# Context keys projected channel-major from a transposed copy of the context, and turned back by TensorE

## The diff under test

The host also hands over the context with channels on the partitions (a second input of the same size, 256 KB a pair, loaded beside the first), the last rows likewise, and the key bias as a column. PE projects a pair with the weights held still: one product, 128 key channels by 512 rows. The weights are negated at the start, so what follows makes minus the elu: ACT takes exp and then relu(1 - exp), DVE takes the min of that and the biased product in one pass. DVE then runs two batch statistics of 256 columns, which hold the mean and spread of the keys' even and odd columns; GpSimd turns them into the sums once per chunk (as sums over 128, hence HALF). Then four transposes on PE turn the keys back to row-major, and ACT copies them out for the product G. The column sums on PE, GpSimd's folds, ACT's square and the key bias product go away. The sign is taken back in the head mask.

```diff
             def load_pair(c, p):
                 wait(sp, "G_ps", i - 3)
+                sp.dma_start(CTXT[:, p % 4], ctx_t[bass.ds(i, 1)].rearrange("o c n -> (o c) n")).then_inc(
+                    sem(f"ctx_t_in{p % 4}"), 16)
                 sp.dma_start(CTX[:, p % 4], ...)
...
-            def ctx_T(c, p):
-                pe.wait_ge(sem(f"ctx_in{p % 4}"), 16 * (2 * c + p // 4 + 1))
-                wait(pe, "CT_sb", i)
-                transposes(p_CT, lambda j: CTX[:, p % 4, j // 2, j % 2, :], ident).then_inc(sem("CT_ps"), 1)
             def project_K(c, p):
-                pe.wait_ge(sem("CT_sb"), i + 1)
-                wait(pe, "K_sb", i - 1)
-                bias_mm(p_K[p % 2], BK)
-                for j in range(4):
-                    last = mm(p_K[p % 2][:, j * P:(j + 1) * P], CT[:, p % 2, j, :], w(WK), start=False,
-                              stop=True, skip_group_check=True)
-                last.then_inc(sem("K_ps"), 1)
+                pe.wait_ge(sem(f"ctx_t_in{p % 4}"), 16 * (2 * c + p // 4 + 1))
+                wait(pe, "KT", i - 1)
+                mm(p_K[p % 2][:, :], w(WK), CTXT[:, p % 4], start=True, stop=True).then_inc(sem("K_ps"), 1)
+            def turn_K(c, p):
+                pe.wait_ge(sem("KT"), i + 1)
+                wait(pe, "K_sb", i)
+                transposes(p_T, lambda j: KT[:, p % 2, j * P:(j + 1) * P], ident).then_inc(sem("T_ps"), 1)
...
             def make_scores(c, p):
-                pe.wait_ge(sem("K_fold"), i + 1)
-                for kind in range(2):
-                    for b in range(2):
-                        at = 256 + kind * CHUNK_B + 2 * p + b
-                        mm(p_S[:, at:at + 1], K_fold[:, p % 2, kind, b, :], ones_f[:, 0:1], start=True, stop=True)
...                                             (step, PE)
+                    if s >= 1:
+                        turn_K(c, s - 1)
                     project_K(c, s)
-                    if s < PAIRS - 1:
-                        ctx_T(c, s + 1)
+                    if s >= 2:
+                        make_scores(c, s - 2)
                     if s >= 1:
                         make_G(c, s - 1)
-                    if s >= 2:
-                        make_scores(c, s - 2)
...                                             (ACT)
-            def copy_CT(c, p): ...
-            def square_K(c, p): ...
+            def copy_K(c, p):
+                act.wait_ge(sem("T_ps"), i + 1)
+                wait(act, "G_ps", i - 1)
+                copy(K[:, p % 2].rearrange("p b j d -> p (b j d)"), p_T[:, :]).then_inc(sem("K_sb"), 1)
             def exp_K(c, p):
-                A(E_K[:, p % 2], p_K[p % 2][:, :], ACT.Exp).then_inc(sem("K_exp"), 1)
+                A(E_K[:, p % 2], p_K[p % 2][:, :], ACT.Exp, bias=col(C_BK), scale=-1.0).then_inc(sem("K_exp"), 1)
+                act.wait_ge(sem("K_exp"), i + 1)
+                A(E_K[:, p % 2], E_K[:, p % 2], ACT.Relu, bias=ones_f[:, 0:1], scale=-1.0).then_inc(sem("K_cap"), 1)
...                                             (step, ACT)
+                    if s >= 1:
+                        copy_K(c, s - 1)
                     exp_K(c, s)
-                        copy_CT(c, s + 1)
-                        square_K(c, s - 1)
                         copy_G(c, s - 1)
...                                             (DVE)
             def make_K(c, p):
-                elu("K_em1", i + 1, E_K[:, p % 2], p_K[p % 2][:, :],
-                    K[:, p % 2].rearrange("p b j d -> p (b j d)"), "K_sb")
+                ve_.wait_ge(sem("K_cap"), i + 1)
+                wait(ve_, "T_ps", i - 1)
+                STT(KT[:, p % 2], p_K[p % 2][:, :], minus_bk[:, 0:1], E_K[:, p % 2], ALU.add,
+                    ALU.min).then_inc(sem("KT"), 1)
+            def sum_K(c, p):
+                ve_.wait_ge(sem("KT"), i + 1)
+                for b in range(2):
+                    last = v.bn_stats(k_stats[:, 2 * p + b, :], KT[:, p % 2, 2 * b * P:2 * (b + 1) * P])
+                last.then_inc(sem("k_stats"), 1)
...                                             (POOL)
-            def fold_K(c, p): ...               # two adds of 128x256 per pair
+            def sum_k(c): ...                   # seven adds and products of at most 128x32 per chunk
```

More of the change, by code:

```diff
@@ L34, with perceiver_kernel @@
 W_PARTS = (WQ, WO, W_COLS)
[L36 to L41, removed]
+(C_BV, C_G1, C_B1, C_G2, C_B2, C_MK, C_MV, C_MR, C_DECAY, C_FIRST, C_CMK, C_CMR, C_CLIPX, C_CLIPD, C_BK) = range(15)
+N_COLS = 15
+BQ, BO = range(2)
+HALF = 128.0
+SETUP_V = {name: n + 1 for n, name in enumerate((
+    "consts", "minus_WK", "bias_parts", "bv_diag", "left_neg", "left_KT", "left_K", "left_parts", "bv_mask"))}
+SETUP_A = {name: n + 1 for n, name in enumerate(("decay_exp", "clip_exp", "left_exp", "left_cap"))}
+def perceiver_kernel(nc, x, ctx, ctx_t, left_t, weights, columns, biases, out):
     x_v = x.rearrange("(c q) s d -> c (q s) d", c=CHUNKS).rearrange("c (j p) d -> c p j d", p=P)
@@ L97, in perceiver_kernel @@
         ones3 = sb("ones3", [3, P], BF16)
[L98 to L101, removed]
+        bias_in = setup_buf((2, D))[0:1]
+        bias_left = setup_buf((2, D))[0:1]
+        bias_parts = setup_buf((3, 2, D), BF16)[0:1]
+        bias_rows = sb("bias_rows", [3, 2, D], BF16)
         ident = W[:, IDENT:IDENT + P]
@@ L111, in perceiver_kernel @@
         left_T = setup_buf((P,))
-        left_e = setup_buf((D,))
+        left_e = setup_buf((B,))
+        left_neg = setup_buf((B,))
         left_K = setup_buf((D,))
@@ L132, in perceiver_kernel @@
         CTX = sb("CTX", [P, 4, 2, 2, D])
-        CT = sb("CT", [P, 2, 4, P])
-        E_K = sb("E_K", [P, 2, 4 * D])
+        CTXT = sb("CTXT", [P, 4, 4 * P])
+        E_K = sb("E_K", [P, 2, 4 * P])
+        KT = sb("KT", [P, 2, 4 * P])
         K = sb("K", [P, 2, 2, 2, D])
-        K_sq = sb("K_sq", [P, 2, 2, D])
-        K_fold = sb("K_fold", [P, 2, 2, 2, D])
+        minus_bk = sb("minus_bk", [P, 1])
+        k_stats = sb("k_stats", [P, CHUNK_B, 6])
+        k_means = k_stats[:, :, :].rearrange("p b (h n) -> p b h n", n=3)[:, :, :, 1]
+        k_spread = k_stats[:, :, :].rearrange("p b (h n) -> p b h n", n=3)[:, :, :, 2]
+        k_mean_sq = sb("k_mean_sq", [P, CHUNK_B, 2])
+        k_var = sb("k_var", [P, CHUNK_B, 2])
         G = sb("G", [P, 2, 2, D])
@@ L225, in perceiver_kernel @@
         hq_v = [k_flat[:, 0:TOK], k_flat[:, TOK:2 * TOK], E_K[:, 0], E_K[:, 1]]
-        hq_w = CT[:, :, :, :].rearrange("p k j d -> p (k j d)").bitcast(BF16)[:, 0:4 * TOK].rearrange(
+        hq_w = KT[:, :, :].rearrange("p k n -> p (k n)").bitcast(BF16)[:, 0:4 * TOK].rearrange(
             "p (k t) -> p k t", k=4)
-        p_CT, p_K0, p_K1, p_G, p_S, p_0, p_1, p_2 = (
-            bank(n) for n in ("p_CT", "p_K0", "p_K1", "p_G", "p_S", "p_0", "p_1", "p_2"))
+        p_T, p_K0, p_K1, p_G, p_S, p_0, p_1, p_2 = (
+            bank(n) for n in ("p_T", "p_K0", "p_K1", "p_G", "p_S", "p_0", "p_1", "p_2"))
         p_K = [p_K0, p_K1]
-        ZQ_BANK, GATE_BANK, UP_BANK = [p_CT, p_S], [p_K0, p_K1, p_G], [p_0, p_1, p_2]
+        ZQ_BANK, GATE_BANK, UP_BANK = [p_T, p_S], [p_K0, p_K1, p_G], [p_0, p_1, p_2]
         CK_BANK, MIX_BANK = [p_2, p_0, p_2, p_0], p_1
-        DRAIN_CK_BANK, DRAIN_MIX_BANK = [p_CT, p_G, p_S, p_K0], p_K1
+        DRAIN_CK_BANK, DRAIN_MIX_BANK = [p_T, p_G, p_S, p_K0], p_K1
         LAST = CHUNKS - 1
@@ L271, in _ @@
             sp.dma_start(bias_in[:, :, :], biases).then_inc(sem("biases_in"), 16)
+            sp.dma_start(left_T[:, :], left_t).then_inc(sem("left_T_in"), 16)
+            sp.dma_start(COL[:, :], columns).then_inc(sem("columns_in"), 16)
             sp.dma_start(left_in[:, :], ctx[:, N_CTX - 1, :]).then_inc(sem("left_in"), 16)
@@ L312, in _ @@
             load_pair(0, 0)
-            sp.dma_start(COL[:, :], columns).then_inc(sem("columns_in"), 16)
             load_weights(1)
-            sp.wait_ge(sem("bias_parts"), 1)
+            sp.wait_ge(sem("setup_v"), SETUP_V["bias_parts"])
             sp.dma_start(bias_rows[:, :, :], bias_parts[:, :, :, :]).then_inc(sem("bias_rows"), 16)
@@ L550, in step @@
                 for s in range(PAIRS):
+                    if s >= 1:
+                        turn_K(c, s - 1)
+                    if s == 0 and first:
+                        turn_K(k, PAIRS - 1)
                     project_K(c, s)
-                    if s < PAIRS - 1:
-                        ctx_T(c, s + 1)
-                    elif more:
-                        ctx_T(c + 1, 0)
+                    if s >= 2:
+                        make_scores(c, s - 2)
+                    if s < 2 and first:
+                        make_scores(k, PAIRS - 2 + s)
                     if s >= 1:
@@ L559, in step @@
                         make_G(k, PAIRS - 1)
-                    if s >= 2:
-                        make_scores(c, s - 2)
-                    if s < 2 and first:
-                        make_scores(k, PAIRS - 2 + s)
```

(112 more changed lines are left out.)

39 lines of the change are left out of this document (16 added, 23 removed).

## The computation

```python
# x: (128, 32, 128)   ctx: (128, 257, 128)   H = 16 heads of d = 8
q = elu(heads(layernorm(x) @ Wq.T + bq))
k = elu(heads(ctx @ Wk.T + bk))                # (B, H, 257, 8)
v = heads(ctx @ Wv.T + bv)
k = k / (norm(k, axis=2) * sqrt(32))           # norm over the context rows, per channel
q = q / (norm(q, axis=3) * sqrt(d))
scores = einsum('bhsd,bhse->bhde', k, v)       # linear attention: d x d per head
x = x + einsum('bhsd,bhde->bhse', q, scores) @ Wo.T + bo
x = x + rwkv_block(layernorm(x))               # time mix with a scan over the 32 tokens, channel mix
x = x + quantised_ffn(layernorm(x))            # fake-quantised gate, up and down products
```

## Baseline

| | |
|---|---|
| time of the profiled execution | 634.08 us |
| its span | 632.3 us |
| mean granted TensorE clock | 0.893 |
| busy: PE, DVE, ACT, POOL | 536.9, 498.3, 297.7, 279.0 us |
| 30 to 80 us: PE, DVE busy, granted clock | 50.00, 24.96 us, 0.90 |
| 80 to 140 us | 60.00, 40.66 us, 0.97 |
| 440 to 490 us | 40.61, 41.04 us, 0.80 |
| 490 to 560 us | 36.38, 53.64 us, 0.70 |
| 560 to 632 us | 30.42, 58.76 us, 0.59 |
| chain that ended last, by engine | PE 69%, DVE 20%, issue 5%, ACT 3% |

### One profiled run, no edit

How to read it: one execution, slowest core, us unless ns; L and a number is a source line. 1 busy time by engine, 2 the same in 40 slices (tenths; PEclk the granted TensorE clock), 3 DMA queues, 4 the chain that set the end, 5 groups by cost and what they waited for, 6 DMA issues and landing times.

```text
span 632.3 us, 10850 instructions
## 1 busy us (share of the span) xinstructions
PE 536.9 (85%) x3473; PEld 424.0 (67%) x3475; DVE 498.3 (79%) x1125; ACT 297.7 (47%) x550; POOL 279.0 (44%) x291
## 2 busy tenths in 40 slices
PE   5999999999999999999999999999877719255233
PEld 3888888788778878877887788778765516221033
DVE  6554447778969996999799789969986988579597
ACT  2444245545454556455544563555343314277282
POOL 0323134456439544844665386438622233312223
PEclk9999799999999999999999999999977659767655
DMA  4421122112101211111111011111000000000013
GB/s 124 148 78 48 32 69 71 34 54 68 42 28 54 69 34 32 48 58 33 52 50 52 17 57 61 37 34 35 2 0 1 1 0 1 1 0 0 2 33 100
DMA packets 32202, 26.18 MB, mean 41 GB/s; under 512 B 2692, under 2 KB 31752, under 8 KB 32040
## 3 DMA queue, kind: packets, MB, share of 16 engines
q1 hardware_dynamic: 32168, 25.76, 13.6%
HBM read 23.45 MB, written 2.29 MB: 41 GB/s over the span
## 4 chain that ended last, share of the span: by engine, by line
PE 69%; DVE 20%; issue 5%; ACT 3%; POOL 1%; DMA 0%; DVEq 0%; SPq 0%; POOLq 0%
PE p_K L371 10%; PE p_S L396 8%; PE p_G L383 6%; PE p_S L398 5%; PE p L433 4%; PE p_CT L355 4%; PE p_G L384 4%; PE p L530 3%; DVE arena L1021 3%; PE p L501 3%; PE p_K L350 3%; PE p_G L385 3%; PE p L469 2%; DVE h_in L1021 2%; PE p L355 2%
## 5 line engine op out<-in xcount | busy, mean ns | idle before, releaser
L709 ACT ACTIVATE E_K<-p_K 128x512 f32<-128x512 f32 x64 | 38.3, 598 | 121.9 <-PE p_K L371 120.8
L1491 POOL TENSOR_TENSOR K_fold<-K_sq 128x256 f32<-128x256 f32 x64 | 51.8, 810 | 76.9 <-ACT K_sq L715 76.8
L371 PE MATMUL p_K<-W,CT 128*128 128x128 f32 x512 | 79.2, 301 | 0.0
L371 PEld LDWEIGHTS p_K<-W,CT 128*128 128x128 f32 x512 | 66.4, 202 | 15.1 <-issue 15.1
L396 PE MATMUL p_S<-ones_f,K_fold 128*128 128x1 f32 x512 | 68.8, 255 | 0.0
L396 PEld LDWEIGHTS p_S<-ones_f,K_fold 128*128 128x128 f32 x512 | 63.6, 195 | 4.2
L1489 POOL TENSOR_TENSOR K_fold<-K 128x256 f32<-128x256 f32 x64 | 56.0, 875 | 22.0 <-DVE K L975 12.5
L1002 DVE TENSOR_TENSOR scores<-p_S,W 128x256 f32<-128x256 f32 x64 | 26.9, 421 | 43.7 <-PE p_S L398 27.8
L973 DVE TENSOR_SCALAR E_K<-E_K 128x512 f32<-128x512 f32 x64 | 37.1, 580 | 29.8 <-ACT E_K L709 29.7
L383 PE MATMUL p_G<-K,CTX 128*128 128x128 f32 x256 | 57.6, 308 | 2.3 <-DVE K L975 2.0
L384 PE MATMUL p_G<-K,CTX 128*128 128x128 f32 x256 | 50.4, 279 | 0.0
(11 more groups left out here) (242 smaller groups left out, 1222.1 us busy)
## 6 DMA issues: line engine op xcount, KB each, us to landing
CTX<-in_ctx SPq DMA_DIRECT2D x64, 256.0 KB, 2.6
xt<-in_x SPq DMA_DIRECT2D x8, 256.0 KB, 2.5
x_again<-in_x SPq DMA_DIRECT2D x8, 256.0 KB, 2.8
out_dram<-Z SPq DMA_DIRECT2D x8, 256.0 KB, 2.3
left_rows<-left_store SPq DMA_DIRECT2D x96, 6.0 KB
W<-in_weights SPq DMA_DIRECT2D x1, 1456.0 KB, 6.8
W<-in_weights SPq DMA_DIRECT2D x1, 192.0 KB, 2.9
left_store<-arena SPq DMA_DIRECT2D x1, 192.0 KB, 3.0
```

The source lines that it names most:

```text
L371: last = mm(p_K[p % 2][:, j * P:(j + 1) * P], CT[:, p % 2, j, :], w(WK), start=False, stop=True, skip_group_check=True)
L1491: TT(K_fold[:, p % 2, 1], K_sq[:, :, 0, :], K_sq[:, :, 1, :], ALU.add).then_inc(sem("K_fold"), 1)
```

## Forecast, written ahead of the run

TensorE was taken to bound the loop, with DVE next once TensorE is relieved. From 632 us, minus 20 in the five full chunks, minus 31 in the first three, plus 3 for clock, gives 584 us, range 562 to 610.

## Measured

Faster: a run takes 6.2% less time than it did.

The changed kernel takes 594.01 us (median of 12 runs, 588.87 to 602.72) against 633.72 us before on the same chip: a ratio of 0.938, with a 95% interval of 0.9345 to 0.9415. Two of the 12 runs, 598.12 and 602.72 us, fell in a slower state and are left out of the ratio. The profiled execution took 595.99 us, its span is 594.1 us, and its mean granted clock is 0.856.

What follows compares the result with a forecast made beforehand.

Steps and rivals of the forecast that it cites:

- In the loop TensorE sets the pace: Loop before the change: TensorE limits it, busy 59.39 of 60 us at full clock, with DVE already at 52.98.
- TensorE sheds 1.55 us a pair: TensorE in the loop: column sums 1.05 us, key bias 0.38 and part of the projection go, leaving about 5.8 us a pair.
- The first three chunks get nearly the whole saving, about 31 us: First three chunks: DVE is half idle, so TensorE's saving comes nearly whole, 24 pairs times 1.3 us, about 31 us.
- The round itself: Each pair's new chain in the loop, project, exp, relu, elu on DVE, turn: some 4 us, shorter than a step.
- DVE gets in the way first in the full chunks, 6.8 us a pair: Five full chunks: DVE needs 6.4 to 6.65 us a pair; with uneven steps 6.8, saving 40 times 0.5, about 20 us.
- The clock: Drain and FFN after the loop, otherwise unchanged: a thinner TensorE stream may cost a few us of clock, counted as +3.
- The turn behind DVE's scans: Strongest opposing case, in the loop: TensorE idles behind DVE's long scan steps, clock 0.8, 645 us; chance of any slowdown 0.03.

## Looking back

### Why the prediction was right, and where its terms were off

The time was put at 584 us, with a range of 562 to 610. It came out at 594.01 us, ratio 0.938 (0.9345 to 0.9415): right in direction and range, with a gain of 39.7 us where 48 had been forecast. The loop works 8 chunks of 8 steps, one pair of sequences a step; chunks 3 to 7, counted from 0, are the full ones. In the two profiled executions the forecast and the measured terms are: first three chunks -31 and -19.7 us, full chunks -20 and -16.2, the part after the loop +3 and -1.3, the part before it 0 and -1.0. So 15 us too much in the loop were made good in part by 5 us outside it, which is luck.

**The main cause of the gain: TensorE, which paced the loop, sheds the one-column products that summed the keys.** They were 68.8 us of its busy time. With only these products taken out of the kernel before, and the folds that fed them kept, it took 601.35 us against 634.93: 33.6 us, or 5.2%, where the whole change brings 6.2%. The strongest rival was that GpSimd's folds and ScalarE's squares had held the loop up. Taking those out alone brought 0.9% (ratio 0.9913), about 5.5 us, although they were 108 us of GpSimd's busy time and 40 us of ScalarE's. The gains do not add up, though. With the one-column products put back into the changed kernel (four products a pair, 61.8 us of busy time) it took 611.63 us, still 3.65% or 23 us faster than the kernel before. So the rest of the change (the shorter projection, the missing key bias, the folds and squares gone, the new passes on DVE) is worth 3.65% while the products are there and about 1% once they are gone, and the products are worth 5.2% in the kernel before and 2.6% in the changed one. The likely reason, which no run isolates, is that either part takes TensorE out of the lead (0.45 us a pair of the rest is TensorE's work too), and then the second has little left to free. How much of the rest belongs to the projection, the bias or DVE's passes was not tried one by one.

**"In the loop TensorE sets the pace": right.** It was busy 59.4 of 60 us at a granted clock of 1.00. Of 78 us of busy time that it lost (536.9 to 459.1), 39.7 reached the end; the rest became waits and a lower clock.

**"TensorE sheds 1.55 us a pair": a little too much.** That sum adds busy times, and neighbouring products overlap at their ends. By starts in the timeline of before, the column products took 311.34 - 310.42 = 0.92 us of TensorE's order, the bias 307.50 - 307.18 = 0.32, and the projection 308.49 - 307.50 = 0.99 against 0.86 after. That is 1.37 us a pair. In the full chunks a pair took 7.5 us before; less 1.4 this leaves 6.1, where 5.8 was forecast, and TensorE was then busy 49.12 us in a chunk of 8 pairs, 6.14 a pair.

**"The first three chunks get nearly the whole saving, about 31 us": this is the term that was mis-sized.** The prediction took 1.3 us for each of the 24 pairs, 10.4 a chunk, because DVE is half idle there. They gave 19.7 us: 2.3, 11.4 and 6.0. Nineteen of the 24 steps did as forecast and became 1.3 us shorter on average. The other five became longer, by 5.3 us together, and that is the whole shortfall: the first two steps of the first chunk (4.1 and 3.9 us before, 5.2 each after), its seventh (5.5, then 6.8), and the sixth and eighth of the third chunk (4.8 and 5.3, then 5.5 and 6.2). What failed is the overlap that was assumed: in three of the five, TensorE stood at the turn (the four transposes that make the keys row-major again) because DVE, whatever its average, had a stretch without a gap and the awaited keys behind it; the other two are the very first round and what followed it. The seventh step of the first chunk in the changed kernel's timeline:

```profile
40.84 0.72 ACT L712 ACTIVATE E_K<-E_K,ones_f 128x512 f32<-128x512 f32 x1
...
41.14 0.90 DVE L1328 TENSOR_SCALAR arena<-arena 128x128 bf16<-128x128 f32 x6
...
42.41 0.41 DVE L967 TENSOR_SCALAR arena<-arena 128x512 f32<-128x512 f32 x1
...
42.85 0.69 DVE L969 TENSOR_TENSOR arena<-arena,p 128x512 f32<-128x512 f32 x1
43.46 0.74 DVE L984 SCALAR_TENSOR_TENSOR KT<-p_K,minus_bk,E_K 128x512 f32<-128x512 f32 x1
...
44.26 0.89 PE L368 MATMUL p_T<-W,KT 128*128 128x128 f32 x4 [2.33 <-DVE KT L984]
...
44.94 1.92 PE L376 MATMUL p_K<-CTXT,W 128*128 128x512 f32 x2
```

The relu of this pair is done at 41.56 us, but DVE first finishes small passes over the FFN's weights and the elu of the queries, and takes the keys up at 43.46. TensorE stands 2.33 us, and the projection behind that takes 1.92 us instead of 1.02, at a granted clock of 0.59 (44.3 to 48.5 us). In the third chunk DVE, which had been busy 41 of 52 us there even before, held the turn up by 2.12 and 1.71 us. In the first step of all there was no earlier pair to work on: TensorE stood 2.46 us for the first exp, relu and DVE pass, where it had stood 0.69 before. The projections behind that stop took 1.91 and 1.92 us, and the records were short again only at 23.9 us, against 19.6 in the kernel before. That second loss is partly luck: with only GpSimd's channel-mix squares moved ahead of an add, which touches nothing this early, the stop was the same 2.46 us, the records were short again at 20.3 us and the second step took 3.8. Of the 122 us before the fourth chunk TensorE waited 11.3 at the turn. The kernel before without its column products has no turn in this place and kept its whole saving in these three chunks (21.9 us, 0.91 a step). The prediction did say that TensorE would wait for DVE at the turn and that uneven steps would cost something; it priced that only for the full chunks.

The round itself, from project through exp, relu and elu on DVE back to the turn, was put at 4 us and is 3.8. It bounds the leanest steps: they took 3.83 us with and without the statistics, though TensorE had 3.4 us of work in one. They had taken 4.8 to 5.2 us before, so this cost little against the 1.3 forecast.

**"DVE gets in the way first in the full chunks, 6.8 us a pair": the size was about right, the reason half of it.** The pair went from 7.5 us (293.2 us over 39 steps) to 7.1 (277.0 over 39), 0.4 shorter where 0.5 was expected, and the full chunks gave 16 us where 20 were expected; the 7.3 us that the prediction started from had three short steps of the third chunk in its stretch. The statistics took 0.418 us each (0.4 expected). But DVE came to 5.9 to 6.2 us of busy time a pair (47.3 to 49.5 in a chunk), not 6.4 to 6.65, and was not full. With the statistics removed its busy time fell by 31 us, and the kernel gained only 15. A limit that the prediction did not see stood beside it. GpSimd works the four squares of the channel mix (5.85 us) after an add that waits for DVE's scan, and TensorE, now early, stood 3.05 us for them in every full chunk. Moving the squares ahead of that add took this wait away and brought about 7 us. In the chunks whose clock had been 0.97 it brought next to nothing; in one of them the sixth step gave up 3.8 us and the seventh took 3.3 back on DVE's order. It brought 4.9 us in the last three chunks, where the clock had been 0.88 to 0.91 and was now 0.95 to 0.97. With the squares moved and the statistics out the kernel took 572.18 us, and TensorE still waited at the turn. So in the full chunks two orders, GpSimd's and DVE's, lie close behind each other, neither alone is "the" limit, and much of what lifting one brings is the clock that then stays up. That last part is read from one trace of each kernel.

**The clock: it was put into the tail, and it fell in the loop.** In the whole of a full chunk before, the granted clock was 1.00, the upper level of 2.4 GHz. After TensorE's stop for the squares the records of the changed kernel show a mixture with the lower level, 1.2 GHz (windows of the stop, the product behind it, and the same pair one chunk later):

```profile
225.90:228.90 3.00, 0.00 (x0) 0.00 (x0) 2.79 (x9) 1.53 (x3) 2.99 (x3) 0.99 0.70 203
228.90:234.20 5.30, 5.26 (x33) 5.26 (x34) 3.78 (x12) 0.00 (x0) 2.69 (x2) 0.68 0.01 3
281.00:284.50 3.50, 0.51 (x5) 0.25 (x3) 3.26 (x10) 1.68 (x4) 3.50 (x3) 0.85 0.75 217
284.50:291.20 6.70, 6.65 (x35) 6.65 (x36) 3.77 (x12) 0.00 (x0) 2.69 (x2) 0.57 0.01 2
```

The channel-mix product, 3.74 us at full clock before, took 5.41 us at 0.68 and 6.57 us at 0.57. That is 1.7 to 2.8 us a chunk on top of the 3 us of waiting, 11.7 us over the five full chunks (the product took 5.46, 5.41, 6.57, 6.46 and 6.45 us). With the column products put back the stop was 1.4 us in a full chunk and the product took 3.84, so there the clock did not fall. The full chunks with a granted clock of 0.97 took 54.8 and 55.6 us, and those with 0.91 and 0.88 took 58.1 and 58.0. In the tail, where 3 us were set aside for it, the clock was 0.67 before and 0.66 after, and the tail became 1.3 us shorter. The Trainium skill, page "TensorE: Matmul & The Clock Gate", section "What's actually happening", says that the array's clock follows how busy TensorE has lately been and has these two levels; the trace agrees, with no instruction at all on TensorE for 3.0 us ahead of the 0.68.

**The turn behind DVE's scans, with a clock of 0.8 and 645 us, did not come.** The longest single wait at the turn in the full chunks was 1.7 us, and the clock over a full chunk did not fall below 0.88.

### What to carry to other kernels

A saving on the engine that paces a loop is worth its full size only until the next order of work is reached, so what two parts of a change bring one by one can add up to more than both together. The step-by-step lengths of both kernels, side by side, show which step grew, and the instruction that ends the wait there is where the gain went. Before moving a latency chain (here product, exp, relu, elu) ahead of the next product on the same engine, look in the trace for the stretches in which the engine that finishes the chain has no gap. Its average busy share does not show them, and the first round, with nothing earlier to fill it, counts too. After a stop look at the granted clock of what follows: in this kernel a stop of 3 us made the product behind it 1.7 to 2.8 us longer. And count a shed product by the distance between starts, not by its busy time.

### What the runs showed of the hardware

- A one-column fp32 product is far from free: eight records (four products) with a fresh 128x128 weight tile each took 0.92 us from start to start, 0.115 us a record, while their weight loads were busy 0.97 us. A projection of 512 rows took 0.86 us with the weights held and 0.99 us as four products that load the data as weights.
- DVE's min-and-add over 128x512 fp32 in SBUF took either 0.39 to 0.43 us (44 of 64) or 0.85 to 0.96 (20 of 64) in the kernel before, and each of the 20 long ones overlapped one of GpSimd's folds in time. With the folds and ScalarE's squares taken out one long one of 64 was left, 0.85 us, beside another GpSimd add, and the mean fell from 580 to 424 ns. Of the 44 short ones 15 overlapped another GpSimd instruction, and one a fold. The Trainium skill, page "SBUF — State Buffer", section "SBUF: two separate sides", describes ports that DVE and GpSimd share as a lock held for a whole instruction; the run without folds agrees in that 19 of the 20 long executions went with them, and no run here shows the lock itself.
- ScalarE's exp of the same 128x512 tile from PSUM took 598 ns with constants and 688 ns once its bias was a column, 90 ns more. The Trainium skill, page "ScalarE: Activation LUTs", section "What ACT_TABLE_LOAD costs", gives about 93 ns for such an operand; the trace agrees.
- A second context copy of 256 KB a pair raised the loop's traffic from 46 to about 85 GB/s, and the waits of TensorE after show no stop on these loads.
